# Second-layer weight splits issued in the first layer, with another engine order and other PSUM banks

### What is the reference?

```python
x = x + _L0_conv_ref(_gn(x), ...)
x = _L1_conv_ref(x, ...)
t = _to_tokens(x)
t = t + _L2_attn_ref(_ln_t(t), ...)   # softmax(q k^T, diagonal masked) v, projected
t = t + _L2_ffn_ref(_ln_t(t), ...)
t = t + _L3_attn_ref(_ln_t(t), ...)   # softmax(q k^T, causal) v, projected
t = t + _L3_ffn_ref(_ln_t(t), ...)

def ffn(x, gate_w, gate_b, w1, b1, w2, b2):      # both layers
    probs = softmax(x @ gate_w + gate_b)
    masked = probs * top_2_mask(probs); masked = masked / (masked.sum(-1) + 1e-9)
    h = gelu(einsum("bsd,edh->ebsh", x, w1) + b1)   # 4 experts, 96 -> 384
    y = einsum("ebsh,ehd->ebsd", h, w2) + b2        # 384 -> 96
    return einsum("bse,ebsd->bsd", masked, y)
```

### What was edited?

The splits of the second layer's weights leave the convolution and go into the lists of the transformer: the scale of the queries and both halves of `w1_low` on VectorE, `qk_high` and both halves of `w1_high` on ScalarE, `qk_low` on GpSimd. TensorE waits for two low parts at the transformer's start instead of four, and for the others ahead of the second layer's steps. The lists of TensorE, ScalarE and VectorE get another order and other waits, `keep_warm` other counts and places, and all tables of banks other numbers. `add_bias(2)` moves behind `add_expert(3, 2)`. The diff, cut to its core (a line of "..." marks what is left out):

```diff
@@ -227,6 +227,8 @@
     m.s_zero, m.s_zero_last = sem("windows_zeroed"), sem("last_windows_zeroed")
     m.s_pad, m.s_side, m.s_set = sem("pads_zeroed"), sem("side_path"), sem("attention_set")
     m.s_win = sem("windows")
+    m.s_qk2_scaled, m.s_qk2_high, m.s_qk2_low, m.s_w12_high, m.s_w12_low = (
+        sem(f"second_{n}") for n in ("query_weights_scaled", "qk_high", "qk_low", "w1_high", "w1_low"))
     m.s_high, m.s_low, m.s_scaled = sem("weights_high"), sem("weights_low"), sem("query_weights_scaled")
     with ExitStack() as ctx:
         def sb(name, shape, dt=F32):
@@ -628,9 +630,6 @@
             pool.wait_ge(m.s_side, 1)
             attention_constants(m, pool)
             pool.sem_inc(m.s_set, 1)
-            second = m.layers[1]
-            pool.wait_ge(m.s_high, 4)
-            pool.tensor_tensor(second.qk_low[:, :, :, :], second.qk, second.qk_high[:, :, :, :], ALU.subtract).then_inc(m.s_low, 1)
 
         def tensor(pe):
             keep_warm(nc, m, EMPTY_BANK, FILL[0])
@@ -668,10 +667,6 @@
             nc.scalar.preload_act_table(ACT.Gelu)
 
             second = m.layers[1]
-            act.wait_ge(m.s_w1[1], 16)
-            nc.scalar.copy(second.w1_high[:, :], second.w1[:, :]).then_inc(m.s_high, 1)
-            act.wait_ge(m.s_scaled, 2)
-            nc.scalar.copy(second.qk_high[:, :, :, :], second.qk).then_inc(m.s_high, 1)
             for u in range(U):
                 act.wait_ge(s_sum, u + 1)
                 nc.scalar.activation(chan[:, N * u:N * (u + 1)], pre[:, N * u:N * (u + 1)], ACT.Gelu).then_inc(s_gl, 1)
@@ -684,15 +679,10 @@
             nc.vector.transpose(rows[:, :, :].rearrange("p c x -> p x c"), m.xpw[:, :].rearrange("c (k x) -> c x k", x=WW)).then_inc(s_row, 1)
             columns(dve, nc.vector.tensor_copy, 0, s_colk)
 
-            first, second = m.layers
+            first = m.layers[0]
             dve.wait_ge(m.s_high, 2)
             nc.vector.tensor_tensor(first.qk_low[:, :, :, :], first.qk, first.qk_high[:, :, :, :], ALU.subtract).then_inc(m.s_low, 1)
-            dve.wait_ge(m.s_att[1], 48)
-            nc.vector.tensor_scalar(second.qk[:, 0, :, :], second.qk[:, 0, :, :], float(D) ** -0.5, None, ALU.mult).then_inc(m.s_scaled, 1)
-            dve.wait_ge(m.s_high, 2)
             nc.vector.tensor_tensor(first.w1_low[:, :], first.w1[:, :], first.w1_high[:, :], ALU.subtract).then_inc(m.s_low, 1)
-            dve.wait_ge(m.s_high, 3)
-            nc.vector.tensor_tensor(second.w1_low[:, :], second.w1[:, :], second.w1_high[:, :], ALU.subtract).then_inc(m.s_low, 1)
             dve.wait_ge(s_cv, REG)
             found = ps[:, CONV_BANK[0]:EMPTY_BANK + 1, 0:P].rearrange("p r (c x) -> p x r c", x=WW)
             nc.vector.transpose(back[:, :, :], found).then_inc(s_ch, 1)
@@ -721,18 +711,18 @@
         "hidden", "gelu", "result", "added", "bias_added"))
     s_store, s_turned = sem("tr_stored"), sem("cv_tokens")
     ps = m.ps
-    FIRST_TURN = (7, 0, 0, 0)
-    SECOND_TURN = (1, 1, 7, 5)
-    ROWS = (2, 6, 7, 0)
-    CHAIN = (3, 4, 1, 3)
-    PAIR = ((1, 3, 5), (4, 4, 6), (7, 1, 6), (6, 3, 7))
-    SCORES = ((2, 5, 0), (0, 6, 0), (5, 0, 2), (1, 5, 2))
-    WEIGHTS = ((4, 2, 4), (1, 6, 0), (3, 1, 5), (2, 5, 0))
-    HIDDEN = ((0, 3, 2, 7, 5, 1, 5, 2, 4, 6, 0, 7),
-              (7, 0, 2, 4, 6, 4, 3, 5, 2, 7, 7, 4),
-              (4, 1, 0, 6, 1, 4, 0, 1, 2, 5, 4, 2),
-              (2, 6, 0, 1, 4, 3, 5, 1, 7, 6, 3, 2))
-    RES = ((0, 3, 6, 5), (2, 3, 6, 0), (7, 6, 3, 7), (4, 5, 1, 4))
+    FIRST_TURN = (7, 3, 7, 7)
+    SECOND_TURN = (0, 6, 0, 1)
+    ROWS = (3, 4, 3, 3)
+    CHAIN = (2, 5, 1, 0)
+    PAIR = ((1, 6, 5), (0, 2, 6), (1, 2, 0), (2, 5, 4))
+    SCORES = ((1, 6, 4), (4, 0, 3), (5, 1, 5), (4, 1, 3))
+    WEIGHTS = ((0, 2, 6), (6, 4, 0), (0, 4, 2), (5, 0, 2))
+    HIDDEN = ((7, 2, 1, 3, 2, 0, 3, 7, 4, 3, 7, 1),
+              (1, 7, 0, 1, 4, 5, 4, 4, 7, 0, 4, 0),
+              (5, 6, 7, 2, 7, 6, 3, 2, 1, 4, 5, 0),
+              (7, 4, 0, 7, 6, 1, 0, 3, 0, 2, 1, 7))
+    RES = ((6, 2, 2, 3), (3, 1, 7, 2), (4, 6, 2, 5), (7, 4, 4, 5))
...
     with ExitStack() as ctx:
         def sb(name, shape, dt=F32):
@@ -851,9 +841,15 @@
                     elif e:
                         link(pool.tensor_tensor(bias[:, u, :, :], bias[:, u, :, :], term[:, u, :, :], ALU.add))
 
+            def second_qk_low():
+                f = m.layers[1]
+                pool.wait_ge(m.s_qk2_high, 1)
+                pool.tensor_tensor(f.qk_low[:, :, :, :], f.qk, f.qk_high[:, :, :, :], ALU.subtract).then_inc(m.s_qk2_low, 1)
+
             pool.wait_ge(m.s_w2, 16 * LAYERS)
             deviations(0, 0)
             deviations(1, 0)
+            second_qk_low()
             deviations(0, 1)
             gate_exponential(0)
             deviations(1, 1)
@@ -1016,7 +1012,7 @@
                 ins.then_inc(s_Y[u], 1)
 
             pe.wait_ge(m.s_set, 1)
-            pe.wait_ge(m.s_low, 2 * LAYERS)
+            pe.wait_ge(m.s_low, 2)
             pe.wait_ge(m.s_w2, 16 * LAYERS)
             keep_warm(nc, m, 2, WARM[5])
             turn(0, 0)
@@ -1025,25 +1021,29 @@
             pair(0, 1)
             turn(1, 0)
             pair(0, 2)
+            keep_warm(nc, m, 0, 3)
+            scores(0, 0)
             pair_of_high(1, 0)
-            scores(0, 0)
+            pe.wait_ge(s_xT[0], 1)
+            scores(0, 1)
+            scores(0, 2)
             pair_of_low(1, 0)
-            scores(0, 1)
-            pe.wait_ge(s_xT[1], 1)
-            scores(0, 2)
-            values(0)
-            pe.wait_ge(s_st[1], 1)
+            pe.wait_ge(s_mx[0], 1)
             pair(1, 1)
             pe.wait_ge(s_mx[0], 2)
+            values(0)
             pair(1, 2)
-            keep_warm(nc, m, 2, 2)
+            pe.wait_ge(s_xT[1], 1)
             turn_maxima(0)
+            keep_warm(nc, m, 1, 4)
...
@@ -1055,12 +1055,10 @@
             turn_out(0)
             transposed_scores(1, 1)
             project(0)
-            pe.wait_ge(s_ex[1], 1)
             transposed_scores(1, 2)
             weighted_values(1, 0)
             weighted_values(1, 1)
             turn(0, 1)
-            keep_warm(nc, m, 0, 1)
             turn_heads(1)
             hidden(0, 0)
             hidden(0, 1)
...
             hidden(0, 3)
+            pe.wait_ge(s_h[0], 2)
             hidden(0, 4)
             project(1)
             pe.wait_ge(s_sc[0], 1)
             hidden(0, 5)
-            result(0, 0)
-            pe.wait_ge(s_h[0], 5)
+            pe.wait_ge(s_h[0], 4)
             hidden(0, 6)
             hidden(0, 7)
-            pe.wait_ge(s_tk[1], 1)
             hidden(0, 8)
+            result(0, 0)
+            result(0, 1)
+            pe.wait_ge(s_h[0], 7)
             hidden(0, 9)
-            result(0, 1)
-            pe.wait_ge(s_ac[0], 1)
+            pe.wait_ge(s_h[0], 8)
             hidden(0, 10)
             turn(1, 1)
             hidden(0, 11)
-            pe.wait_ge(s_h[0], 10)
+            pe.wait_ge(s_ac[0], 2)
             result(0, 2)
             pe.wait_ge(s_h[0], 12)
             hidden_of_high(1, 0)
...
@@ -1139,69 +1139,68 @@
             pair(3, 2)
             project(2)
             values(3)
-            keep_warm(nc, m, 2, 6)
+            keep_warm(nc, m, 0, 6)
             scores(3, 0)
             turn(2, 1)
             scores(3, 1)
-            hidden_of_high(2, 0)
             pe.wait_ge(s_mx[1], 4)
+            pe.wait_ge(m.s_w12_low, 1)
+            hidden(2, 0)
+            hidden(2, 1)
             scores(3, 2)
-            hidden_of_low(2, 0)
-            hidden(2, 1)
             hidden(2, 2)
...
             result(2, 3)
             hidden(3, 0)
             hidden(3, 1)
+            hidden(3, 2)
             gate_products(3)
-            hidden(3, 2)
+            pe.wait_ge(s_h[1], 13)
             hidden(3, 3)
             hidden(3, 4)
+            pe.wait_ge(s_sc[1], 2)
             hidden(3, 5)
-            pe.wait_ge(s_sc[1], 2)
+            pe.wait_ge(s_h[1], 15)
             hidden(3, 6)
+            hidden(3, 7)
             pe.wait_ge(s_h[1], 16)
-            hidden(3, 7)
-            pe.wait_ge(s_h[1], 17)
             result(3, 0)
+            result(3, 1)
+            pe.wait_ge(s_h[1], 19)
             hidden(3, 8)
             hidden(3, 9)
-            pe.wait_ge(s_h[1], 18)
             hidden(3, 10)
-            pe.wait_ge(s_h[1], 19)
-            result(3, 1)
+            pe.wait_ge(s_ac[1], 5)
             hidden(3, 11)
+            pe.wait_ge(s_ac[1], 6)
             result(3, 2)
-            pe.wait_ge(s_ac[1], 5)
             result(3, 3)
 
...
@@ -1270,30 +1269,42 @@
                 nc.scalar.activation(hid[:, (E * n + step // HC) % HIDS, step % HC, :], hidden_slot(n, step), ACT.Gelu,
                                      bias=m.layers[l].b1[:, step:step + 1]).then_inc(s_h[u], 1)
 
+            def second_qk_high():
+                f = m.layers[1]
+                act.wait_ge(m.s_qk2_scaled, 1)
```

(152 more changed lines are left out.)

### What did one profiled run look like?

The page is one execution under the profiler, slowest core; times in us unless marked ns, Lnnn a source line. Parts: engine busy times, 40 slices in busy tenths (PEclk is TensorE's granted clock), DMA queues, the critical chain, the costliest instruction groups (busy, mean ns, idle before and its releaser), DMA issues.

```text
span 138.8 us, 3141 instructions; the slowest of 8 cores (134.7 to 138.8 us)
## 1 busy us (share of the span) xinstructions
PE 127.4 (92%) x1236; PEld 94.8 (68%) x1236; DVE 94.2 (68%) x282; ACT 73.6 (53%) x150; POOL 53.1 (38%) x80
## 2 busy tenths in 40 slices
PE   6599998997978999999899999999999999999991
PEld 2144345863953577556579999979586778899991
DVE  6445973786988579986477667978667974367432
ACT  3014425143936285676956626926877396936530
POOL 8559952105662400000207817640202046522660
PEclk9999999999999999999999999999999999999999
DMA  4999999900000000000000000000000000001001
GB/s 92 237 293 288 195 198 212 271 38 5 5 5 0 5 2 0 0 0 5 2 0 5 0 0 2 0 5 0 0 0 5 0 0 5 0 0 28 0 5 31
DMA packets 2515, 6.73 MB, mean 48 GB/s; under 512 B 1090, under 2 KB 1314, under 8 KB 2372
## 3 DMA queue, kind: packets, MB, share of 16 engines
q1 hardware_dynamic: 2388, 6.37, 19.1%
q10 hardware_dynamic: 112, 0.15, 0.4%
HBM read 6.33 MB, written 0.20 MB: 47 GB/s over the span
## 4 chain that ended last, share of the span: by engine, by line
PE 67%; DVE 14%; ACT 8%; DMA 3%; issue 3%; POOL 3%; DVEq 0%; ACTq 0%; POOLq 0%
PE ps L1013 15%; PE ps L996 8%; PE ps L364 7%; PE ps L652 4%; PE ps L1001 4%; DMA x<-in_x 3%; PE ps L938 3%; PE ps L890 3%; PE ps L915 3%; DVE tr_max L1460 3%; PE ps L951 2%; PE ps L942 2%; ACT tr_pT L1244 2%; PE ps L919 2%; ACT tr_hidden L1270 1%
## 5 line engine op out<-in xcount | busy, mean ns | idle before, releaser
L1270 ACT ACTIVATE tr_hidden<-ps,in 128x256 f32<-128x256 f32 x48 | 19.8, 474 | 14.6 <-PE ps L1001 9.4
L1013 PE MATMUL ps<-in,tr_hidden 128*128 128x96 f32 x192 | 23.5, 273 | 0.0
L1013 PEld LDWEIGHTS ps<-in,tr_hidden 128*128 128x128 f32 x192 | 22.8, 192 | 0.1
L833 POOL TENSOR_SCALAR tr_var<-tr_mv 128x2 f32<-128x2 f32 x8 | 1.9, 233 | 43.4 <-DVE tr_mv L1408 43.4
L198 PE MATMUL ps<-zeros 128*128 128x512 bf16 x50 | 15.6, 448 | 1.2 <-DVE zeros L473 1.2
L996 PE MATMUL ps<-tr_x_high,w_high 96*128 96x256 f32 x48 | 15.5, 324 | 0.0
L1555 DVE SCALAR_TENSOR_TENSOR tok<-ps,tr_gates,tok 128x96 f32<-128x96 f32 x32 | 8.6, 312 | 7.8 <-PE ps L1013 7.4
L1001 PE MATMUL ps<-tr_x_low,w_high 96*128 96x256 f32 x48 | 13.8, 287 | 0.0
L1460 DVE TENSOR_REDUCE tr_max<-ps 128x4 f32<-128x1024 f32 (+2 forms) x12 | 12.8, 1086 | 1.2 <-PE ps L919 1.1
L364 PE MATMUL ps<-ca_xn,ca_taps 96*96 96x450 f32 (+5 forms) x36 | 13.5, 526 | 0.0
L996 PE MATMUL ps<-tr_x_high,w_low 96*128 96x256 f32 x48 | 13.5, 281 | 0.0
(11 more groups left out here) (204 smaller groups left out, 263.2 us busy)
## 6 DMA issues: line engine op xcount, KB each, us to landing
in<-in_in SPq DMA_DIRECT2D x2, 774.0 KB, 13.5
windows<-in_windows SPq DMA_DIRECT2D x8, 168.0 KB, 10.7
w<-in_w SPq DMA_DIRECT2D x2, 576.0 KB, 11.2
in<-in_in SPq DMA_DIRECT2D x2, 327.8 KB
ca_taps_spread<-in_taps_k SPq DMA_DIRECT2D x1, 324.0 KB, 4.8
ca_taps_spread<-in_taps_v SPq DMA_DIRECT2D x1, 324.0 KB, 6.4
const<-in_const SPq DMA_DIRECT2D x1, 305.0 KB, 6.8
x<-in_x SPq DMA_DIRECT2D x1, 192.0 KB, 4.4
```

What stands on the lines that cost most here:

```text
L1013: ins = nc.tensor.matmul(ps[:, RES[n][e], C * t:C * (t + 1)], hid[:, (E * n + e) % HIDS, c, P * t:P * (t + 1)], m.layers[l].w2[:, HC * e + ...
L1270: nc.scalar.activation(hid[:, (E * n + step // HC) % HIDS, step % HC, :], hidden_slot(n, step), ACT.Gelu, bias=m.layers[l].b1[:, step:step ...
```

### How long did it take before?

| what | before |
|---|---|
| time, median of 3 runs | 139.78 us (139.41 to 140.74) |
| the profiled execution, its own time | 140.7 us |
| its span on the slowest core (core 5) | 138.8 us |
| spans of the 8 cores | 134.7 to 138.8 us |
| mean granted TensorE clock of the cores | 0.975 to 1.0 |
| TensorE products busy | 127.4 us (92%) |
| VectorE busy | 94.2 us (68%) |
| ScalarE busy | 73.6 us (53%) |
| GpSimd busy | 53.1 us (38%) |
| share of TensorE in the chain that ended last | 67% |

### What was predicted before the run?

VectorE (50 to 60 us), then TensorE (80 to 90 us) bound the kernel. Terms: -0.2 + 0.1 - 0.3 - 0.4 + 0.3 - 0.3 = -0.8 us, from 139.78 to 139.0 us; range 137.2 to 141.2 us.

### What happened to the run time?

The edit cost 0.79% of the run time.

| | before | after |
|---|---|---|
| time, median of 16 runs each | 139.63 us | 141.01 us |
| ratio, 95% interval | | 1.0079 (1.0047 to 1.0112) |
| profiled execution, its span | 140.7, 138.8 us | 141.2, 139.3 us |
| first norm operation of image 0 to the last `add_expert` operation, start to start | 136.05 - 45.98 = 90.07 us | 136.55 - 45.38 = 91.17 us |
| the same distance on all 8 cores | 90.07 to 90.10 us | 91.13 to 91.17 us |

What follows compares the result with a forecast made beforehand.

Steps and rivals of the forecast that it cites:

- a late second half of w_high: Slower case: ScalarE's second half of w_high (0.75 us) delays the second image's high parts; whole case 2.0 us, 141.8 us.
- exposed fills: Slower case, transformer: the fill products of keep_warm are exposed for 0.9 us more; part of 2.0 us together.
- a new PSUM bank: Slower case: one new PSUM bank makes a TensorE stage wait; part of 2.0 us together, for 141.8 us.
- Splits off the path in the convolution: Convolution's end: GpSimd's qk_low no longer runs while cv_pre is made; 0.2 us gained.
- The other pieces: Transformer: splits return in holes, w_high and qk_high where ScalarE waits, w_low where VectorE waits; 0.1 us lost together.
- The earlier maxima: Transformer: first maxima no longer wait for the second image's stack (0.68 us); half counted, 0.3 us gained.
- The copy of outT off ScalarE: Transformer: the outT copy (0.37 us) leaves ScalarE just ahead of the second image's exponentials; all counted, 0.4 us gained.
- The four net fill products: TensorE, transformer: four more fill products net, 1.2 us if all exposed; most fall into waits, so 0.3 us lost.
- The later expert stages: Later expert stages, full of TensorE work: their new order gains 0.3 us.

### Why was the prediction wrong?

The forecast was 139.0 us, 0.8 us faster. The kernel became 0.8% (1.1 us) slower, at 141.01 us. That lies inside the range given with the forecast (137.2 to 141.2 us), but by a cause that the forecast did not hold: none of its terms was this one, and neither were the ways it named to a slower kernel (a late second half of w_high, exposed fills, a new PSUM bank). With the new order, its fills and its banks kept and all splits back in the convolution, the kernel was no slower than before (ratio 0.9974, 0.9920 to 1.0028).

**The main cause, which the forecast missed.** The forecast said that the splits, moved into the transformer, come back in holes of the engines, for 0.1 us. It worked that out for ScalarE's and VectorE's pieces. GpSimd's subtraction qk_low, the longest of them, was counted only for what it would free in the convolution and not for what it would meet at its new place: a term put at nothing without a reason. There it started 0.06 us ahead of VectorE's norm of the second image. Both read and write SBUF alone, and the norm stood for as long as the subtraction ran: 2.06 us for two operations that otherwise take 0.57 us. TensorE's turn of that image (the transposition of its normed tokens) came 1.4 us later, and as TensorE works in order, the first image's products behind the turn waited too. With that subtraction held back until the norm was written, and nothing else altered, the ratio to the kernel before fell from 1.0079 to 0.9984, and the path from the first norm to the last add from 91.17 to 89.86 us. With the subtraction alone moved into the old order, that path grew from 90.07 to 90.65 us.

The kernel before already showed the same thing the other way round: qk_low, 2.85 us long, had started 1.2 us before VectorE's w_low ended (both have two inputs in SBUF), and at the new place it took 1.81 us. The 1.0 us between them was a wait, and the forecast read it as work. The Trainium skill, "SBUF — State Buffer", section "Who interferes with whom", says that VectorE and GpSimd share one pair of SBUF ports as an exclusive lock, taken by a `tensor_scalar` in a 2-port mode and, on the read side, by an instruction with two SBUF inputs, and that "issue order, not op shape, decides who blocks". The traces agree: 1.5 us of stretch on VectorE where GpSimd came first, 1.0 us on GpSimd where VectorE came first, and none on two VectorE operations with an input in PSUM that started while the subtraction ran (1.42 us for the two, as without it). Which of the two ports the norm waited for, the runs don't tell.

**Splits off the path in the convolution, 0.2 us gained there.** The forecast expected cv_pre, VectorE's operations behind the convolution, to become quicker once qk_low no longer ran beside them. It did on the core that it was read from: the first cv_pre operation took 0.67 us for 0.79, and from cv_back to the first norm it is 4.93 us for 5.00. There qk_low ended 0.39 us after cv_pre had begun. But on the seven other cores of that execution it ended 0.20 us after that moment at the latest, the same distance was 4.87 to 4.88 us there, and the changed kernel, with 4.93 to 4.94 us on every core, lost 0.06 us on them. With all splits back in the convolution and the new order kept it was 4.94 to 4.95 us on seven cores too, so this loss comes with the order and not with the splits.

**The other pieces, 0.1 us lost.** The pieces of ScalarE and VectorE cost nothing: with all splits back in the convolution the path from the first norm to the last add was 89.86 us, as with only GpSimd's held back. The second half of w_high, which the forecast feared for delaying the second image, took 0.84 us (a half was put at 0.75), and ScalarE then sat idle for 1.83 us.

**The earlier maxima, 0.3 us gained.** The first image's score maxima no longer wait for a stack of the second image (the low parts of its queries and keys). Without the stall, that is with GpSimd's subtraction held back, the turn of the first maxima came 0.65 us sooner (54.75 - 45.06 = 9.69 us behind the first norm, for 56.32 - 45.98 = 10.34), but the stacks of the second image had to be made after it. Its first maximum started at 57.72 - 45.06 = 12.66 us, for 58.55 - 45.98 = 12.57, and the heads of the first image were copied after 17.04 us for 17.07. All of that gain was gone. In both kernels VectorE worked without a pause that the profile lists from the first image's first maximum to the second's, so its total set the pace there, which the forecast said and still counted half. The rows, of the kernel before and then of the one without the stall:

```profile
56.32 0.44 PE L926 MATMUL ps<-ident_r,maxima 128*128 128x128 f32 x2
...
58.55 1.21 DVE L1460 TENSOR_REDUCE tr_max<-ps 128x4 f32<-128x1024 f32 x1
...
63.05 0.48 ACT L1250 COPY tr_heads<-ps 128x384 f32<-128x384 f32 x1 [1.20 <-PE ps L955]
...
69.85 0.56 DVE L1442 COPY tr_heads<-ps 128x384 f32<-128x384 f32 x1 [0.31 <-PE ps L955]
```

```profile
54.75 0.41 PE L923 MATMUL ps<-ident_r,maxima 128*128 128x128 f32 x2
...
57.72 1.22 DVE L1487 TENSOR_REDUCE tr_max<-ps 128x4 f32<-128x1024 f32 x1
...
62.10 0.48 ACT L1250 COPY tr_heads<-ps 128x384 f32<-128x384 f32 x1 [1.20 <-PE ps L952]
...
68.66 0.56 DVE L1469 COPY tr_heads<-ps 128x384 f32<-128x384 f32 x1
```

**The copy of outT off ScalarE, 0.4 us gained.** The copy of the first image's attention output (outT) went from ScalarE to VectorE, out of the way of the second image's exponentials. Between the first image's heads and the second's the kernel without the stall gained 0.24 us: 6.56 us (68.66 - 62.10) for 6.80 us (69.85 - 63.05). The copy, half of w_low and the exponentials all changed place there, so the share of each isn't shown.

**The four net fill products, 0.3 us lost.** Ahead of the first transposed scores four fills ended at 57.66 us in the changed kernel, the copied maxima they would have waited for at 57.52 us: they filled a hole, and cost about 0.1 us. Ahead of the first scores three more end, without the stall, at 49.86 us, when the second stack that the scores need is written (49.87 us): they cost nothing. With the stall they lie on the path for up to 0.67 us.

**The later expert stages, 0.3 us gained.** Nothing was gained by their new order: from the second image's heads to the last add it is 66.26 us without the stall, for 66.20 before. TensorE is busy for 65.55 us of that in both kernels, which leaves an order of the same products next to nothing to save.

So without the stall the whole new order was worth 90.07 - 89.86 = 0.21 us (0.03 up to the first heads, 0.24 to the second, less 0.06 behind them), and its ratio can't be told from 1. With the stall the path is 1.31 us longer, which makes the 1.10 us that were measured. The forecast's 0.8 us would have been too much even had it priced the stall.

### What carries over to other kernels?

Before an operation is moved to GpSimd, or moved on it, look at what VectorE starts within its length at the new place: an operation whose tensors all lie in SBUF can stand for as long as GpSimd's takes (here 1.82 us for 0.33), while the two fed from PSUM passed. Not every operation from SBUF to SBUF stands: the aggregations of the second image's statistics took 0.25 us beside GpSimd's power operation, as elsewhere. Such a wait is in no idle time; compare the length of an operation with the same operation elsewhere in the trace. Where the work has slack, as here until the second layer, hold it back by one semaphore until the critical operation is done. And read such an overlap on all cores: how the engines of a core lie to one another differs from core to core, and here a reading of the slowest core alone gave a gain that seven of eight did not have.

### What did the runs show that was not expected?

The stall shows up as 1.82 us of busy time for an operation that takes 0.33 us. The busy total of VectorE rose from 94.2 to 95.6 us, and is 94.4 us with GpSimd's subtraction held back.

The wait ended a little before GpSimd's operation did, by its record. Taking 0.33 us of work off the stretched operation, an estimate, the norm was let go at 49.20 us, 0.26 us ahead of the recorded end of qk_low; in the old order with the subtraction alone moved it comes to 0.26 us too. That also fits cv_pre in the kernel before: started 0.39 us before the end of qk_low it was stretched by 0.12 us only, and on the cores where it started 0.20 us before that end it wasn't stretched.

The same GpSimd subtraction took 1.81 to 1.84 us in the three kernels that ran it in the transformer, and 2.85 and 2.89 us in the two where VectorE's w_low had started first.

A fill product that costs nothing in one kernel can cost in another. In the chain of work that ended last, the three fills ahead of the first scores lie exposed in the changed kernel, and with the subtraction held back they don't appear: there the scores wait for a stack anyway. The rows of this chain, of the changed kernel and then of the other:

```profile
47.71 2.07 DVE tr_xn L1440 x2
...
50.95 0.67 PE ps L198 x3
51.62 0.43 PE ps L911 x3
```

```profile
49.19 0.70 DVE tr_stack L1479
49.89 0.04 issue
49.93 0.50 PE ps L912 x4
```

So up to 0.67 us of the 1.31 us came through fills that the stall had put on the path. No run takes them out, so their share isn't shown.

And the cores start their transformers at such different times that spans (137.6 to 139.3 us) could not rank these kernels, while the distance between two fixed operations agreed within 0.06 us on the eight cores of each trace, and gave 89.86 us twice for two kernels that share their transformer's order.
